# First self-attention of a decoder: another order of the work inside a turn

### What is the reference?

```python
qkv = x @ w_attn + b_attn
q, k, v = jnp.split(qkv, 3, axis=-1)          # 16 heads of 16
att = jnp.einsum('bhqd,bhkd->bhqk', q, k) * (1.0 / jnp.sqrt(jnp.float32(D)))
att = jnp.where(causal[None, None], att, jnp.float32(-jnp.inf))
att = jax.nn.softmax(att, axis=-1)
y = jnp.einsum('bhqk,bhkd->bhqd', att, v)
y = y.transpose(0, 2, 1, 3).reshape(B, T, C)
return y @ w_proj + b_proj
```

### Which lines change?

On TensorE the back transposes of turn k - 2 move from near the end of turn k to its front, ahead of the scores, and take the waits for FREE_BANK with them. The turn's piece follows the second half's transposes and waits for the normalising of the same turn. Heads and projection keep their place. On ScalarE the copy of the heads moves ahead of the first exponential of turn j = 3. On VectorE normalising comes ahead of the maxima, and the copies of keys and values come behind all four maxima.

```diff
-            def turn_begins(k):
-
-                b, j = k // 4, k % 4
-                if k >= 3:
-                    pe.wait_ge(F["o_ready"], k - 2)
+            def outputs_back(k):
+
+                b, j = (k + 2) // 4, (k + 2) % 4
+                pe.wait_ge(F["ot_ready"], k + 1)
+                if k:
+                    pe.wait_ge(F["o_ready"], k)
+                if j == 0 and b + 1 < BATCH:
+                    pe.wait_ge(F["xT_ready"], b + 2)
                 if j == 0 and b >= 2:
                     pe.wait_ge(F["y_ready"], b - 1)
+                if j and b + 1 < BATCH:
+                    pe.wait_ge(F[("q_copied", "k_ready", "v_ready")[j - 1]], b + 2)
                 if j == 3 and b >= 1:
                     pe.wait_ge(F["oT_ready"], b)
-
-            def outputs_back(k):
-                pe.wait_ge(F["ot_ready"], k + 1)
-                b, j = (k + 2) // 4, (k + 2) % 4
-                if b + 1 < BATCH and j < 3:
-                    pe.wait_ge(F[("q_copied", "k_ready", "v_ready")[j]], b + 2)
-                elif b + 2 < BATCH and j == 3:
-                    pe.wait_ge(F["xT_ready"], b + 3)
...
             for k in range(NQUADS + 2):
                 b, j = k // 4, k % 4
+                if k >= 2:
+                    outputs_back(k - 2)
                 if k + 1 < NQUADS:
                     scores(k + 1)
                 if 1 <= k <= NQUADS:
                     probabilities_T(k - 1, 1)
                 if k == 0:
                     pe.wait_ge(F["xT_ready"], 2)
-                turn_begins(k)
...
+                if k == 1:
+                    pe.wait_ge(F["q_copied"], 2)
+                if k >= 2:
+                    pe.wait_ge(F["o_ready"], k - 1)
+                if b + 1 < BATCH and j < 3:
+                    (queries, keys, values)[j](b + 1)
                 if b + 2 < BATCH and j == 3:
-                    pe.wait_ge(F["v_ready"], b + 2)
                     row_transposes(b + 2)
                 if 1 <= k <= NQUADS:
                     outputs(k - 1)
                 if k < NQUADS:
                     probabilities_T(k, 0)
-                if k >= 2:
-                    outputs_back(k - 2)
                 if j == 2 and 1 <= b < BATCH:
+                    if b + 1 < BATCH:
+                        pe.wait_ge(F["v_ready"], b + 2)
                     heads_T(b - 1, k - 1)
                 if j == 3 and 1 <= b < BATCH:
+                    if b + 2 < BATCH:
+                        pe.wait_ge(F["xT_ready"], b + 3)
                     project(b - 1, k - 1)
...
             for k in range(NQUADS + 1):
                 b, j = k // 4, k % 4
-                if k < NQUADS:
-                    exponential(k, 0)
                 if j == 3 and 1 <= b:
                     heads_out(b - 1)
                 if k < NQUADS:
+                    exponential(k, 0)
                     exponential(k, 1)
...
+                if k >= 2:
+                    normalise_quad(k - 2)
                 if k + 1 < NQUADS:
-                    maxima(k + 1, 0)
-                    maxima(k + 1, 1)
+                    for g in range(4):
+                        maxima(k + 1, g)
                 if b + 1 < BATCH and j == 1:
                     key_rows(b + 1)
                 if b + 1 < BATCH and j == 2:
                     value_rows(b + 1)
-                if k + 1 < NQUADS:
-                    maxima(k + 1, 2)
-                    maxima(k + 1, 3)
-                if k >= 2:
-                    normalise_quad(k - 2)
```

### What does the profiler show before the change?

How to read it: one execution, slowest core, us unless ns; L and a number is a source line. 1 busy time by engine, 2 the same in 40 slices (tenths; PEclk the granted TensorE clock), 3 DMA queues, 4 the chain that set the end, 5 groups by cost and what they waited for, 6 DMA issues and landing times.

```text
span 1088.6 us, 17298 instructions
## 1 busy us (share of the span) xinstructions
PE 784.6 (72%) x4739; PEld 540.9 (50%) x4741; DVE 585.6 (54%) x2057; ACT 451.6 (41%) x1122; POOL 125.4 (12%) x128
## 2 busy tenths in 40 slices
PE   5897677768658999923688874778869617999950
PEld 3665445447556777712456543344444413666630
DVE  3557433545514666648657768756778231322338
ACT  1888433333113444400487860857667301111100
POOL 1210011100460000046000000000000041000023
PEclk9999789867888999966699996888695657999985
DMA  9930090000155556633000002800000012111012
GB/s 304 361 131 2 29 431 3 0 1 1 58 192 152 183 183 184 184 99 97 1 2 1 2 1 103 361 0 0 0 1 1 0 57 69 39 48 48 25 53 87
DMA packets 65411, 95.11 MB, mean 87 GB/s; under 512 B 7632, under 2 KB 59216, under 8 KB 63824
## 3 DMA queue, kind: packets, MB, share of 16 engines
q1 hardware_dynamic: 60752, 81.89, 21.9%
q0 software_dynamic: 4608, 12.59, 3.6%
HBM read 55.66 MB, written 38.80 MB: 87 GB/s over the span
## 4 chain that ended last, share of the span: by engine, by line
PE 52%; DVE 17%; ACT 12%; issue 11%; POOL 5%; DMA 3%; ACTq 0%; DVEq 0%; SPq 0%; POOLq 0%
PE psum L781 12%; PE psum L797 8%; PE psum L494 5%; POOL sorted_x L2145 4%; ACT expert_in L1372 3%; PE psum L992 3%; PE psum L907 3%; PE psum L771 3%; PE psum L486 3%; PE psum L788 2%; PE psum L919 2%; PE psum L563 2%; PE psum L478 1%; DVE y_acc L1810 1%; PE psum L883 1%
## 5 line engine op out<-in xcount | busy, mean ns | idle before, releaser
L781 PE MATMUL psum<-expert_in,work 128*128 x576 | 148.8, 388 | 1.1 <-issue 1.0
L1276 ACT ACTIVATE work<-psum 128x256 f32<-128x256 f32 x120 | 46.2, 385 | 150.0 <-PE psum L771 149.8
L797 PE MATMUL psum<-expert_out,work 128*128 x384 | 105.5, 387 | 0.9 <-DVE work L1790 0.7
L781 PEld LDWEIGHTS psum<-expert_in,work 128*128 128x128 f32 x576 | 86.4, 194 | 38.4 <-issue 37.6
L771 PE MATMUL psum<-const,work 128*128 128x128 f32 x240 | 48.2, 285 | 48.0 <-DMA work<-sorted_x 36.5
L2156 POOL DMA_INDIRECT work<-sorted_y,pos x48 | 46.3, 965 | 315.0 <-DMA sorted_y<-work 301.0
L1775 DVE TENSOR_TENSOR work<-work,psum 128x512 f32<-128x512 f32 x24 | 16.5, 688 | 113.9 <-ACT work L1283 113.9
L1447 ACT ACTIVATE work<-psum,work 128x256 f32<-128x256 f32 x128 | 71.1, 564 | 8.6 <-DVE work L1981 7.9
L1283 ACT ACTIVATE work<-psum 128x64 f32<-128x64 f32 (+1 forms) x120 | 35.9, 299 | 87.5 <-PE psum L781 83.2
L797 PEld LDWEIGHTS psum<-expert_out,work 128*128 128x128 f32 x384 | 63.4, 190 | 7.7 <-issue 2.2
L771 PEld LDWEIGHTS psum<-const,work 128*128 128x128 f32 x240 | 32.1, 144 | 67.7 <-DMA work<-sorted_x 37.7
(11 more groups left out here) (237 smaller groups left out, 1554.4 us busy)
## 6 DMA issues: line engine op xcount, KB each, us to landing
expert_in<-in_expert_in SPq DMA_DIRECT2D x8, 2048.0 KB, 14.6
sorted_x<-zeros SPq DMA_DIRECT2D x15, 1024.0 KB, 11.3
work<-sorted_x SPq DMA_DIRECT2D x120, 128.0 KB, 2.1
sorted_y<-work SPq DMA_DIRECT2D x120, 128.0 KB, 1.8
expert_out<-in_expert_out SPq DMA_DIRECT2D x4, 2048.0 KB, 28.0
w_region<-in_L_attn_w_attn SPq DMA_DIRECT2D x1, 768.0 KB, 5.8
x_res<-in_x SPq DMA_DIRECT2D x1, 768.0 KB, 8.1
sorted_x<-x_res,pos POOLq DMA_INDIRECT x48, 2.4
```

Of the source, the lines that this page charges most:

```text
L781: last = mm(dst, xgT[a][:, kc, :], w, start=kc == 0, stop=kc == 1)
L797: last = mm(bank[moe.y_banks[a]][:, 0:DIM], hidT[a][:, n * 128:(n + 1) * 128], w_d[:, bass.ds(e_d, 1), n, :], start=n == 0, stop=n == n_k - 1)
```

### How long did it take before?

| | before |
|---|---|
| time, median of 3 | 1098.8 us (1096.6 to 1100.32) |
| profiled execution, its own time | 1090.45 us |
| its span | 1088.6 us |
| TensorE busy in the span | 784.6 us (72%) |
| VectorE busy | 585.6 us (54%) |
| ScalarE busy | 451.6 us (41%) |
| 40 to 60 us: TensorE, VectorE, ScalarE busy | 18.39, 12.55, 17.89 us of 20 |
| 100 to 120 us: the same | 13.79, 10.44, 15.80 us of 20 |
| granted TensorE clock at 40 to 60, 100 to 120 us | 1.00, 0.91 |

### Did it help?

The kernel now needs 1.6% more time.

The changed kernel takes 1117.61 us (median of 4 runs, 1113.53 to 1121.92) beside 1099.56 us for the kernel before (4 runs, 1096.6 to 1102.4). The ratio is 1.0165, 95% interval 1.0112 to 1.0218: slower, by 12 to 24 us. The profiled execution took 1114.99 us with a span of 1113.2 us. TensorE is busy 795.5 us (71%), VectorE 588.8 (53%), ScalarE 452.6 (41%): nearly the same instructions, in a longer span.

What follows compares the result with a forecast made beforehand. It took the first self-attention, with TensorE and ScalarE almost full, as the bounding path: near 3 us lost per batch, 12 us over about four batches' worth of turns, 1098.8 + 12 = 1111 us, range 1101 to 1122.

Steps and rivals of the forecast that it cites:

- A loss of 1.2 to 1.4 us in a plain turn: First self-attention: leading back transposes wait for ScalarE's last copy, the sums, so second transposes come 1.2 to 1.4 us later.
- New waits behind the heads and the projection, 1.0 and 1.1 us: Leading back transposes also await ScalarE's heads copy (about 0.8 us) and, next turn, the rows' addition (0.69 us behind projection).
- Waits of 0.63 and 0.72 us won by normalising early: TensorE no longer idles 0.63 us before the heads' transposes and 0.72 us before the projection; normalising is long done.
- 0.4 us a batch won by the copies of keys and values behind the maxima: First self-attention: moving these copies behind the maxima gives perhaps 0.4 us a batch.
- Near 3 us a batch, four batches, 12 us for the stage: First self-attention: 1.4 + 1.2 + 1.0 + 1.1 lost, 0.63 + 0.72 + 0.4 won per batch; 12 us over about four.
- The premise that TensorE and ScalarE are both almost full: First self-attention, roughly 25 to 125 us: both engines almost full, handing work back and forth.
- The other way, 1093 us: ScalarE, heads' copy first, has sums ready; only 1.75 us a batch of won waits stay, about 1093 us; faster 0.07.
- The later stages simply start later: Behind the first self-attention: later stages only shift by its 12 us, giving 1098.8 + 12 = 1111 us.

Runs made afterwards that it cites:

- all six kernels: Before, changed, and four follow-ups: only the copies' new places (0.9991), only back transposes and normalising early (1.0106), sums copied before probabilities (0.9995), back transposes behind scores (1.0003).
- the two with it: The changed kernel (1117.61 us), and it with keys' and values' copies again between maxima and heads' copy again behind the first exponential (1107.82 us, ratio 1.0106).

### Why was the prediction right in sign and low in size?

The forecast was 1111 us, range 1101 to 1122; measured were 1117.61 us. The main cause of the outcome: the back transposes, put ahead of the scores, made TensorE wait 19.6 us in the first self-attention (0.6 before) for copies by ScalarE and an addition by VectorE, while the scores stood behind them with everything ready. The waits that the change removed come to 8 us, and the stage became 11.7 us longer, 123.8 for 112.1. With the back transposes one place later, behind the scores, it took 111.2 us and the kernel 1.0003 times the time before; with ScalarE copying the sums one place earlier, 112.0 us and 0.9995. Either end of that one dependency, moved by one place, gives the loss back.

- *A loss of 1.2 to 1.4 us in a plain turn.* Right in the turn that it was read from, that of the queries: from the first transposes to the second ones it grew from 2.38 to 3.79 us, 1.41 more. In the turn of the keys it grew from 2.22 to 3.29 us, 1.07 more, a little under the range. The idle time itself was 1.68 us in the turn of the queries, where ScalarE is late with its exponentials, and 1.18 us in that of the keys.
- *New waits behind the heads and the projection, 1.0 and 1.1 us.* Right in kind: 1.56 us until the heads are copied and 0.93 us until the rows are added, in three turns each.
- *Waits of 0.63 and 0.72 us won by normalising early.* Right: the heads' transposes waited 3.0 us in all before and 0.8 after, the projections 2.2 us before and no longer for the normalising.
- *0.4 us a batch won by the copies of keys and values behind the maxima.* Not confirmed as a size: with these copies and the heads' copy moved alone the stage was 0.9 us shorter in one profile, and the ratio of times was 0.9991 (0.9955 to 1.0028).
- *Near 3 us a batch, four batches, 12 us for the stage.* The stage's size is right, 11.7 us, in part by luck. The whole batch that was measured grew from 24.94 to 28.52 us, 3.58 against the 2.95 that the terms add up to. But four batches of it do not make up the stage: ahead of that batch the loss was 3.3 us, and in the last two batches with the drain (from 75.68 us before, from 84.59 us after) only 4.8 us, 61.0 for 56.2. The premise that TensorE and ScalarE are both almost full did not hold through the stage: between 100 and 120 us TensorE was busy 13.79 us of 20 before the change.
- *The other way, 1093 us: ScalarE runs ahead and the sums are copied in time.* Did not happen: in ten turns the copy of the sums was what the back transposes waited for, 12.1 us in all. (1.75 us in each of four batches would make 1092.)
- *The later stages simply start later.* This is the step that was not confirmed, and where the forecast fell short: 12 us stand at the low end of the measured 12 to 24 us. In the two profiles the work behind the stage took 956.7 us before and 967.6 us after. But that code is the same in all six kernels, and with the sums copied first it took 967.2 us too, in a kernel that is no slower than before. That the change adds anything behind the stage is not shown.

What the runs do show is that the time of one kernel goes with the mean clock granted to TensorE over the run (as a share of full speed). The kernel before took 1086.19 us in its shortest of 25 runs and 1111.25 us in its longest, with a mean clock of 0.858 and 0.821. Beside runs of it with the nearest mean clock, the four runs of the changed kernel are 11 to 18 us longer (1114.99 us at 0.843 beside 1097.82 and 1098.44 at 0.842; 1113.53 at 0.837 beside 1099.74 to 1102.46 at 0.835; 1121.92 at 0.826 beside 1104.01 at 0.828; 1120.23 at 0.824 beside 1106.82 and 1107.36 at 0.823). The stage's 11.7 us lie in that range.

Nor is the granted clock the cause inside the stage: its mean over the stage was 0.92 before and 0.94 after, and TensorE was busy 90.69 and 91.64 us in it. The rest of the longer stage is waiting (views by stretch: start and end, length, busy us of TensorE, weight loads, VectorE, ScalarE and GpSimd, then the granted clock). The kernel before:

```profile
19.80:131.90 112.10, 90.69 (x866) 65.42 (x864) 64.20 (x372) 80.01 (x193) 13.12 (x9) 0.92 0.43 146
```

The changed kernel:

```profile
21.80:145.60 123.80, 91.64 (x865) 64.99 (x864) 64.62 (x372) 80.95 (x193) 13.09 (x9) 0.94 0.37 125
```

Both engines kept their program's order here. The scores started only behind the back transposes (65.23, then 65.60 us), though with the back transposes put behind them they start as soon as the first transposes are through (59.74, then 60.55 us). The sums were made by 63.25 us (62.39 and 0.86 long) and ScalarE stood idle for 1.14 us ahead of 64.09, yet it copied them only behind the probabilities (64.09, then 64.80). The Trainium skill, page "TensorE: Matmul & The Clock Gate", section "Architectural detail: the array is 16× 32×32, not 1× 128×128", says that the queues of ScalarE and VectorE are strictly first in, first out and that TensorE's can pull weight loads ahead of matmuls in flight; the trace agrees for ScalarE, in the copies at 64.09 and 64.80 us. The Trainium skill, page "Perfetto Trace Analysis", section "Optimization Strategy", says that the same gap coming back again and again can mean too few buffers in SBUF or PSUM. Here it came back in every turn for another reason: the order of two copies on ScalarE, and swapping them took the waits from 19.6 to 9.4 us without one more buffer.

### What carries over to other kernels?

Before an operation is moved to the head of an in-order engine's turn, look at who makes its operand and when: if that is the last thing another engine does, all work behind it, however ready, takes on that wait. Put work that is ready ahead of work that waits, or make the operand earlier on the engine that produces it; each did the same here. And set the waits that a change removes (8 us) beside those that it makes (19 us) on the same engine, over the whole stage, before the first are counted as a gain.

### What did the runs show of the hardware?

I had not expected the spread of a kernel's time on one core: 25 runs of the kernel before took 1086.19 to 1111.25 us, 2.3% of the least, more than this change is worth. It went with the mean clock granted over the run, from 0.858 in the shortest to 0.821 in the longest; a time is best compared with one at a like clock. Which of the two makes the other no run here shows, and two runs at 0.840 still differ by 5.3 us (1091.0 and 1096.27). The length of one stage, taken between two rows of one profile, told apart kernels that single times could not: the four kernels without the loss had 111.2 to 112.1 us, the two with it 123.8 and 125.1 us.
